# One-hots, level counts and key windows placed at other tiles of a graph kernel's chunk

## The edit

One-hots are issued from tile 3 to tile 29 of a chunk instead of 0 to 36, so that `OH_AT` becomes 3, 5, 7, 10, 12, 14, 17, 19, 21, 24, 26, 29 (before: 0, 3, 6, 9, 13, 16, 19, 22, 26, 29, 32, 36). The level products of a block are cut into pieces of 13 tiles, one behind each of four tiles beginning at 14, 23 and 33 (before: all 49 at once behind 12, 25 and 39). The maxima go from tile 42 to 39, the rows from 41 to 39 on TensorE and from 43 to 41 on ScalarE, and the keys of the next window, in six of the chunks, from 43 to 30.

```diff
-OH_AT = [36 * i // (CB * BB - 1) for i in range(CB * BB)]
-BUILT_AT = [OH_AT[BB * i + BB - 1] + 3 for i in range(CB)]
+OH_AT = [3 + 26 * i // (CB * BB - 1) for i in range(CB * BB)]
+BUILT_AT = [OH_AT[BB * i + BB - 1] + 4 for i in range(CB)]
+PER = 13
 FINISH_AT = 2
-PRESENT_AT = 42
-ROWS_AT = 41
-KEYS_AT = 43
+KEYS_AT = 30
+PRESENT_AT = 39
@@ VectorE, behind tile u
+                        if u == KEYS_AT:
+                            for k in key_batches(c):
+                                window_keys(k)
                         if more:
                             for i in range(BB * len(chunk(c + 1))):
                                 if OH_AT[i] == u:
                                     one_hots(CB * (c + 1) + i // BB, i % BB)
                             if u == PRESENT_AT:
                                 maxima(c + 1)
-                        if u == KEYS_AT:
-                            for k in key_batches(c):
-                                window_keys(k)
@@ ScalarE, behind tile u
-                        if u == ROWS_AT + 2 and more:
-                            key_rows(c + 1)
                         if u == KEYS_AT + 4:
                             for k in key_batches(c):
                                 copy_keys(k)
+                        if u == PRESENT_AT + 2 and more:
+                            key_rows(c + 1)
@@ TensorE
-            def turn_keys(k, c=0):
+            def turn_keys(k):
...
-                    pe.wait_ge(Z["kr_made"], 2 * (c + 2))
+                    pe.wait_ge(Z["kr_made"], 2)
...
-            def levels(b):
+            def levels(b, u0, u1):
                 at, sl = b % CB * LV, b % (2 * CB)
-                pe.wait_ge(Z["cb_read"], BANKS * (b + 1))
-                if b >= CB:
-                    pe.wait_ge(Z["kr_made"], 2 * (b // CB))
-                for u in range(NK):
+                if u0 == 0:
+                    pe.wait_ge(Z["cb_read"], BANKS * (b + 1))
+                    if b >= CB:
+                        pe.wait_ge(Z["kr_made"], 2 * (b // CB))
+                for u in range(u0, u1):
                     last = TE.matmul(mx[:, at:at + LV], Cr[:, sl, u, :], steps[:, u, :], start=(u == 0), stop=(u == NK - 1))
-                last.then_inc(Z["n_made"], 1)
+                if u1 == NK:
+                    last.then_inc(Z["n_made"], 1)
 
             def rows_of(c):
                 if c:
-                    pe.wait_ge(S["keys_made"], max([1] + [k + 1 for e in range(c - 1) for k in key_batches(e)]))
+                    pe.wait_ge(S["keys_made"], max([1] + [k + 1 for e in range(c) for k in key_batches(e)]))
...
                 for b in chunk(0):
-                    levels(b)
+                    levels(b, 0, NK)
@@ TensorE, behind tile u
                         sums(c, u)
+                        if u == KEYS_AT + 2:
+                            for k in key_batches(c):
+                                turn_keys(k)
...
                             for i, b in enumerate(chunk(c + 1)):
-                                if BUILT_AT[i] == u:
-                                    levels(b)
-                            if u == ROWS_AT:
+                                part = u - BUILT_AT[i]
+                                if 0 <= part * PER < NK:
+                                    levels(b, part * PER, min(part * PER + PER, NK))
+                            if u == PRESENT_AT:
                                 rows_of(c + 1)
-                        if u == KEYS_AT + 2:
-                            for k in key_batches(c):
-                                turn_keys(k, c)
```

## The computation

```python
h = jnp.maximum(_layernorm(x, axis=-1), 0.0)
h = h @ Wv + bv                          # 6250 x 256
q = h @ wq + bq
k = h @ wk + bk
e = q[src] + k[dst]
c = jnp.where(e > 0, e, 0.2 * e)
m = jax.ops.segment_max(c, dst, num_segments=n)
ex = jnp.exp(c - m[dst])
s = jax.ops.segment_sum(ex, dst, num_segments=n)
out = jax.ops.segment_sum(h[src] * (ex / s[dst])[:, None], dst, num_segments=n)
x = x + out
```

## Where the time went without the edit

| what | value |
|---|---|
| time, median of 3 runs | 2217.0 us (2216.72 to 2218.83) |
| profiled execution: its own time | 2217.0 us |
| its span in the profile | 2215.1 us |
| granted TensorE clock, mean | 0.971 |
| TensorE busy (PE) | 2062.9 us, 93% |
| weight loads of TensorE (PEld) | 1739.4 us, 79% |
| VectorE busy (DVE) | 1555.8 us, 70% |
| ScalarE busy (ACT) | 1614.6 us, 73% |
| GpSimd busy (POOL) | 106.2 us, 5% |

### Its profile

One profiled execution on the slowest core, in us unless ns is written; L12 is line 12 of the kernel. 1 busy time (PEld: TensorE's weight loads), 2 busy tenths in 40 slices (PEclk: granted clock), 3 DMA queues, 4 the chain that ended last, 5 costly groups with the idle time before them and its releaser, 6 DMA issues.

```text
span 2215.1 us, 36988 instructions
## 1 busy us (share of the span) xinstructions
PE 2062.9 (93%) x14122; PEld 1739.4 (79%) x14122; DVE 1555.8 (70%) x3175; ACT 1614.6 (73%) x3879; POOL 106.2 (5%) x90
## 2 busy tenths in 40 slices
PE   5779999999999999999999999981999999999997
PEld 4668888888888888888888888850888888888886
DVE  7689999999999999999999999882222222222222
ACT  3579889889888888889889889877555555555553
POOL 5110200020000200200000000000000000000000
PEclk9879999999999999999999999995999999999998
DMA  6022112112112112112112112105244333444431
GB/s 180 12 101 88 57 70 89 62 65 88 59 59 88 65 63 88 72 56 88 72 48 89 73 44 88 44 27 203 102 148 146 136 136 136 138 145 149 145 136 47
DMA packets 64514, 204.96 MB, mean 93 GB/s; under 512 B 11341, under 2 KB 50587, under 8 KB 51787
## 3 DMA queue, kind: packets, MB, share of 16 engines
q1 hardware_dynamic: 59851, 195.88, 24.0%
q0 software_dynamic: 2800, 5.33, 0.9%
q10 hardware_dynamic: 1680, 1.31, 0.3%
HBM read 110.99 MB, written 91.51 MB: 91 GB/s over the span
## 4 chain that ended last, share of the span: by engine, by line
PE 78%; DVE 16%; DMA 2%; ACT 2%; issue 1%; DVEq 0%; SPq 0%; ACTq 0%
PE ps_a L1825 25%; PE ps_q L1753 10%; PE ps_k L1753 9%; PE ps_m L1753 9%; PE ps_a L1753 9%; PE ps_o L1789 4%; DVE tl L1378 4%; DVE tl L1372 4%; PE ps_t L1743 3%; PE ps_h L1762 3%; DVE ohl L1357 3%; PE ps_o L1743 3%; DVE ohk L1360 2%; DMA f_in<-x1d 1%; PE ps_t L1781 1%
## 5 line engine op out<-in xcount | busy, mean ns | idle before, releaser
L1825 PE MATMUL ps_a<-halves,tur 128*128 128x512 f32 x2401 | 580.2, 397 | 56.2 <-ACT tur L1634 56.2
L1825 PEld LDWEIGHTS ps_a<-halves,tur 128*128 128x128 f32 x2401 | 449.3, 189 | 149.9 <-issue 56.6
L1571 ACT ACTIVATE tl<-tl,q 128x384 f32<-128x384 f32 (+1 forms) x833 | 502.2, 603 | 34.6 <-DVE tl L1372 34.4
L1372 DVE SCALAR_TENSOR_TENSOR tl<-K,q,K 128x384 f32<-128x384 f32 (+1 forms) x833 | 494.0, 593 | 44.3 <-ACT K L1588 14.3
L1378 DVE SCALAR_TENSOR_TENSOR tl<-tl,Cr 128x384 f32<-128x384 f32 (+1 forms) x833 | 443.4, 532 | 1.8 <-ACT tl L1571 1.2
L1580 ACT ACTIVATE djunk<-Cr 128x384 bf16<-128x384 bf16 (+1 forms) x833 | 427.3, 513 | 0.1
L1753 PE MATMUL ps_q<-hv,tl 128*128 128x257 f32 x1274 | 388.1, 391 | 13.9 <-DVE dx L1406 8.0
L1753 PE MATMUL ps_m<-hv,tl 128*128 128x257 f32 x1176 | 360.9, 389 | 8.6 <-DVE dx L1406 7.4
L1753 PE MATMUL ps_a<-hv,tl 128*128 128x257 f32 x1176 | 359.8, 388 | 8.0 <-DVE dx L1406 7.2
L1753 PE MATMUL ps_k<-hv,tl 128*128 128x257 f32 x1176 | 359.9, 388 | 7.1 <-DVE dx L1406 6.2
L1416 DVE TENSOR_TENSOR usum<-ps_a,ulo 128x256 f32<-128x256 f32 x49 | 20.8, 425 | 477.5 <-ACT ulo L1645 477.5
(11 more groups left out here) (172 smaller groups left out, 1602.1 us busy)
## 6 DMA issues: line engine op xcount, KB each, us to landing
countd<-Cr SPq DMA_DIRECT2D x49, 1568.0 KB, 5.8
ctb<-countd SPq DMA_DIRECT2D x49, 1568.0 KB, 6.8
x1d<-dx SPq DMA_DIRECT2D x49, 128.0 KB, 1.8
f_in<-x1d SPq DMA_DIRECT2D x7, 896.0 KB, 5.2
ux<-x1d SPq DMA_DIRECT2D x49, 128.0 KB, 2.2
dx<-in_x SPq DMA_DIRECT2D x48, 128.0 KB, 2.0
out<-uy SPq DMA_DIRECT2D x48, 128.0 KB, 1.7
xa<-in_x SPq DMA_DIRECT2D x2, 1536.0 KB, 18.7
```

The lines of the kernel that those rows point to most:

```text
L1372: V.scalar_tensor_tensor(out=tl[:, t % NT, 0:n * W], in0=K1[c % 2][:, 0:n * W], scalar=q8[:, u:u + 1], in1=K2[c % 2][:, 0:n * W], op0=ALU. ...
L1571: A.activation(tl[:, t % NT, 0:n], tl[:, t % NT, 0:n], ACT.Exp, bias=q2[:, u:u + 1]) \
L1825: last = TE.matmul(ps_a[b % 2][:, 0:2 * D], tur[j][:, v, :], halves[:, u, :], start=(u == 0), stop=(u == NK - 1))
```

## Expected

TensorE was taken as the limit, with VectorE close behind. Boundary -19, pressed one-hots +40, cut levels and keys +8 gave +29; less 8 for overstated waits, +21 us: 2238 us, range 2200 to 2258.

## On the chip

New time over old: 1.0177, so slower.

The changed kernel takes 2256.6 us (median of 4 runs, 2254.1 to 2258.6) against 2216.9 for the kernel before: 39.7 us more, a ratio of 1.0177 with a 95% interval of 1.016 to 1.0195. The profiled execution is the slowest of the changed kernel's (2259.5 us) and has a span of 2257.6 us, 42.5 more than before.

The account below looks back on a forecast made before the run.

Parts of the forecast that it names:

- VectorE's lack of lead: From the closing operations to tile 13's weights VectorE has 22.2 us of work, TensorE about 19 before wanting them.
- The boundary: At each chunk's start, the wait for the closing operations falls from 1.9 to about 0.7 us: -19 us over 16.
- The pressed one-hots: Twelve one-hots in 26 tiles instead of 36: 2.4 to 3.1 us of new weight waits per chunk, +40 us.
- the 8 taken off: Deducted from the sum, as the same reckoning overstates the earlier kernel's waits at tile 10 by some 0.5 us per chunk.
- The cut level counts: In the touched stage, levels cut in four pieces switch operands 144 times more, perhaps 5 us.
- The keys: Window keys put at tile 30, where VectorE's lead is small, cost a little in six chunks, perhaps 3 us.

## Review

### Why the prediction was right, and which terms were off

The prediction was 2238 us, 21 above before, with a range of 2200 to 2258; the kernel took 2256.6 us, 39.7 above before. Slower was right, and so was the main mechanism, VectorE's lack of lead; the size was half, because the cost of the early keys was put much too small. The measured time lies at the upper end of the range.

**The cause.** Two placements made the loss, and they have one mechanism: VectorE has too little lead to take in more work at that point, and TensorE, which sets the stage's pace, stands until the next weights are made. Pressing twelve one-hot pairs from 33 tiles into 26 cost 24.9 us (2234.5 us against 2209.6, both starting at tile 3 and with the level counts behind the same pairs, all else as before). Moving the window keys from tile 43 to 30 cost 17.6 us (the changed kernel with the keys back stands 22.1 above before). Against them stand 9.8 us gained by starting the one-hots at tile 3, and 7.0 us more were lost with the cut level counts: -9.8 + 24.9 + 7.0 + 17.6 = 39.7. Making each second one-hot for half its elements, 0.41 us less VectorE time per pair, took 51.8 us off the changed kernel and 16.9 off the one before. The Trainium skill says in "Perfetto Trace Analysis", section "Optimization Strategies", that where the matrix engine idles for another engine, the engine that blocks the critical path is the one to improve; this trace agrees, with 38.8 us of waits for VectorE's weights after and 3.6 before.

**The boundary.** The prediction had the wait for the closing operations fall from 1.9 to 0.7 us per chunk once no one-hot stood ahead of them, 19 us in all. It fell from 28.8 to 8.2 us in all, as forecast. As a gain in time it was not there to have: with the one-hots only started at tile 3 and kept wide, waits for weights rose by 10.2 us at tiles 7 and 10, and the chunks behind a boundary that had no stretch of lower clock became at most 0.6 us shorter. That kernel was still 9.8 us faster than before; about half of this came from three stretches of half clock that no longer occurred.

**The pressed one-hots.** The prediction counted VectorE's 22.2 us against TensorE's 19 between the boundary and tile 13 and expected 2.4 to 3.1 us of waits per chunk. Start to start, they delay TensorE by 0.8 us each before tiles 6 and 8, and by 0.5 each before 11 and 13, with 0.4 more at 15 and 22: 3.0 us. The count of instruction times held. Boundary and one-hots together were put at -19 + 40 - 8 = +13 us, and this placement alone, the one-hots at tiles 3 to 29 with all else as before, measured +15.1. That they agree so well is in part luck. Chunks that had no stretch of lower clock before became 1.1 to 1.5 us longer (0.6 for the last), which over sixteen comes to some 21 us, the sum without the 8 taken off. It is the three chunks with a stretch, 83.7 us before and 83.7 with this placement, that brought the total down, and the prediction had no term for the clock.

**The cut level counts.** Put at 5 us for 144 further switches of operands, one for each new piece. Measured 7.0 us, between two kernels that differ in the cut and in maxima and rows three tiles earlier; putting the counts together in the changed kernel gave 9.4 us across two chips, and 0.4 us per chunk in the traces. What the trace shows for it is the return from bf16 to fp32 products, 0.08 to 0.09 us each time; it falls at five further places per chunk and not at nine, as four of the nine new pieces share a return with a half build. Beside the kernel before, whose level products share none, the changed one has three returns more per chunk. The place of the maxima and rows cost nothing that shows: with whole counts, a chunk takes 83.7 us with them at either place.

**The keys, the step that failed.** The prediction gave "perhaps 3 us" to keys at tile 30 in six chunks. They took 17.6. VectorE needs 3.15 us for them; at tile 30 the weights are ready only 0.5 us before TensorE takes them, so that 1.85 us ended as TensorE's wait behind each full batch. At tile 43 of the kernel before they are ready 2.9 us ahead (715.89 and 718.75), and next to no wait follows:

```profile
715.34 0.55 DVE L1378 SCALAR_TENSOR_TENSOR tl<-tl,Cr 128x384 f32<-128x384 f32 x1
...
718.75 0.60 PE L1753 MATMUL ps_m<-hv,tl 128*128 128x257 f32 x2
...
720.10 0.70 PE L1753 MATMUL ps_m<-hv,tl 128*128 128x257 f32 x2
```

The prediction had seen that the lead was small at tile 30 and never set the one number against the other: 3.15 us of work against 0.5 us of lead and the 0.7 us or so that VectorE gains on TensorE up to tile 31 leaves about 2 us per full batch, 10 us for five of them; the sixth is small and cost 0.3. Most of the rest lay outside the sum altogether: in three of these chunks the granted clock fell behind the wait, which cost 1.7 us each time. In the changed kernel:

```profile
718.60:721.90 3.30, 1.45 (x12) 1.19 (x10) 3.27 (x7) 2.05 (x6) 1.61 (x2) 0.99 0.05 12
721.90:725.30 3.40, 3.40 (x15) 2.67 (x15) 2.80 (x6) 2.27 (x7) 2.79 (x3) 0.50 0.28 97
725.30:736.00 10.70, 10.70 (x98) 9.17 (x98) 7.28 (x18) 9.34 (x28) 4.66 (x5) 1.00 0.47 166
```

These are stretches (us, length; then busy us and instructions of PE, PEld, DVE, ACT, POOL; then the granted clock, the DMA share and GB/s). TensorE is busy for 1.45 of 3.30 us, and the clock then is at its lower level, 1.2 GHz, for 3.40 us and back at 2.4 GHz behind. Such a chunk takes 88.3 us where the other full key chunks take 86.6. The batch sizes and the clock together make 15.4 of the 15.5 us by which the sixteen chunk periods differ between the keys at tile 30 and at 43.

**What stays open.** Of the 42.5 us between the two spans, 37.6 lie in the sixteen chunk periods and 4.1 ahead of the first chunk, where nothing moved; there the traces of all these kernels scatter by as much (147 to 151 us to the first product), and I have not traced it further. Each kernel has one trace, so how often the clock falls is known for one execution only: with the keys back at tile 43 that execution had no such stretch and a mean granted clock of 0.975, while two others of the same kernel had 0.971 and took 5 us longer.

### What to carry to other kernels

Before you move work of a second engine, write down that engine's lead over the limiting one at both places, tile by tile, and compare it with the work that is moved: what exceeds the lead becomes a stall, however much slack the engine has on average (VectorE was busy for 78 of 82 us per chunk before, and it is the last few that count). A wait that is taken away while the second engine works without a gap can return further on as another, so the net gain can be far smaller than the wait (here at most 0.6 us of 1.2 to 1.7 per chunk). Work of another data type is better set beside a switch that is there already than cut into pieces of its own (here 0.08 to 0.09 us for each further switch).

### What the runs showed of the hardware

A short stall can cost more than itself. In the kernel before, a wait of about 2.2 us at a boundary was followed three times by 3.40 us at the lower clock:

```profile
727.80:730.90 3.10, 0.88 (x5) 0.76 (x5) 3.03 (x11) 0.43 (x1) 2.49 (x3) 1.00 0.17 46
730.90:734.30 3.40, 3.40 (x17) 2.58 (x15) 3.40 (x6) 0.11 (x1) 2.79 (x3) 0.50 0.52 151
```

The chunks with such a stretch took 83.7 us, their like 82.2, so each drop cost about 1.5 us; the other twelve boundaries, with waits of 1.8 or 2.2 us, had none. In the changed kernel it was three of five waits of 1.85 us. The three kernels with a boundary wait of 0.5 us and the keys at tile 43 (one-hots from tile 3 and wide, pressed alone, and the change with the keys back) had no such stretch in their profiled executions behind the first 6 us of the first chunk, though VectorE's weights made TensorE wait up to 0.7 us several times per chunk. The Trainium skill says in "TensorE: Matmul & The Clock Gate", section "What's actually happening", that the clock has only the two levels of 1.2 and 2.4 GHz and follows how busy the engine has been; the rows agree, with 0.50 and 1.00 in these stretches.

The second thing I had not expected in this size is the price of returning from bf16 products to fp32 ones: start to start the first fp32 pass takes 300 ns behind products of 32 columns and 281 ns behind those of 98, in place of 217, without any wait in the trace. What in the return takes this time the traces don't show.
